# One attention layer with top-2 experts: another order in the first stage and in the drain, gathers that wait tile by tile, and GpSimd scaling and adding the first choices

## The diff under test

- First stage: ScalarE issues the load of the bias column `bk` ahead of Wk and Wq; VectorE takes tile 1's statistics before the first factors; the factors are made in two groups, tiles 0 to 7 on VectorE and 8 to 10 on GpSimd. VectorE sums the bias of matrix 0 over value tiles 3, 4 and 5, that of matrix 1 over 6, 7 and 8. ScalarE turns the second half of w1 of expert 1 before matrix 3's rounding, and sums matrix 3's bias inside the first tile. GpSimd adds the value bias before matrix 3's subtraction.
- Drain: the bias sum of matrix 15 moves behind the last choices, in two halves, and its last half and two subtractions behind `ends_done`. PE splits one product in two around the turning of the last tile. SP's order: the clears go in front of product stores, and SP, not ScalarE, loads the first three blocks' rows, ahead of expert 2's weights. The first block waits for the products of matrix 14 and 15 one by one.
- A table `needs` says for each tile and choice how many blocks must be stored: one matmul more in the last `rank`, which counts the rows of the two last experts tile by tile, and eight table operations on VectorE.
- Gathers wait for `needs` tile by tile. GpSimd weights and adds the first choices (`add_first`), three tiles behind its gathers; VectorE only adds the second ones. The gate weights are made before the blocks.

```diff
@@ -349,7 +354,7 @@
-            t0, n = GROUPS[g]
+            t0, n = FACTORS[g]
@@ -509,24 +514,31 @@
+            load_down(1)
...
-            load_down(1)
             store_product(2 * TILES + 5)
-            load_weights(2)
-            load_down(2)
+            sp.wait_ge(ends_done, 1)
+            clear_ends(0, padded[0])
+            clear_ends(E // 2, padded[1])
...
-            sp.wait_ge(ends_done, 1)
-            clear_ends(0, padded[0])
-            clear_ends(E // 2, padded[1])
+            store_product(2 * TILES + 7)
+            sp.wait_ge(padded[0], 16 * (E // 2))
+            sp.wait_ge(rows_done, 1)
+            sp.wait_ge(scattered, 16 * TOPK * TILES)
+            for i in range(3):
+                row = sp.value_load(at(block_row[0:1, :], i), min_val=0, max_val=E * REGION - P)
+                sp.dma_start(xblk[:, i, :], xs[bass.ds(row, P), :]).then_inc(rows_in[i], 16)
+            load_weights(2)
+            load_down(2)
             load_bias(1)
-            store_product(2 * TILES + 7)
+            store_product(2 * MATS - 2)
             load_bias(2)
+            store_product(2 * MATS - 1)
             store_bias_row(MATS - 1)
-            store_product(2 * MATS - 2)
-            store_product(2 * MATS - 1)
@@ -606,19 +622,20 @@
-            for g in range(1, len(GROUPS)):
-                finish_factors(pool.wait_ge, G, g, pool)
+            finish_factors(pool.wait_ge, G, 1, pool)
...
-            for j in (1, 2, 3):
+            for j in (1, 2):
...
+            matrix_lo(3)
+            sum_lo(3)
@@ -627,12 +644,12 @@
-            sum_lo(MATS - 1)
...
+            sum_lo(MATS - 1)
@@ -664,12 +681,26 @@
+            def add_first(t):
+                n = width(t)
+                pool.wait_ge(gathered[t][0], 16)
+                G.tensor_scalar(picked[:n, t, 0, :], picked[:n, t, 0, :], gates[:n, 0, t:t + 1], None, ALU.mult
+                                ).then_inc(part_added, 1)
+                pool.wait_ge(part_added, 2 * t + 1)
+                G.tensor_tensor(x1[:n, t, :], x1[:n, t, :], picked[:n, t, 0, :], ALU.add).then_inc(part_added, 1)
...
-                done = pool.value_load(table8[0:1, 1, k:k + 1], min_val=1, max_val=BLOCKS)
-                pool.wait_ge(y_out, 16 * done)
-                pool.sem_inc(pool_passed)
                 for t in range(TILES):
+                    if k == 0 and t >= 3:
+                        add_first(t - 3)
+                    if k == 1 and t < 3:
+                        add_first(TILES - 3 + t)
                     n = width(t)
+                    done = pool.value_load(needs[0:1, k, t:t + 1], min_val=1, max_val=BLOCKS)
+                    pool.wait_ge(y_out, 16 * done)
+                    pool.sem_inc(pool_passed)
@@ -723,15 +754,14 @@
+                act.dma_start(wk_raw[:, :, D], bk.rearrange("(k p) -> p k", p=P)).then_inc(wqk_in, 16)
...
-                act.dma_start(wk_raw[:, :, D], bk.rearrange("(k p) -> p k", p=P)).then_inc(wqk_in, 16)
...
-                g = [i for i, (t0, n) in enumerate(GROUPS) if t0 <= t < t0 + n][0]
-                act.wait_ge(factors_done, g + 1)
+                act.wait_ge(factors_done, 1 if t < 2 * PER else 2)
@@ -840,6 +870,8 @@
+                if s == 1:
+                    sum_hi(3)
@@ -861,22 +893,21 @@
+            w1_hi(1, 1, MISC)
             sum_hi(2)
+            keep_product(3)
...
-            keep_product(3)
-            w1_hi(1, 1, MISC)
-            sum_hi(3)
...
-            sum_hi(MATS - 1)
...
+            sum_hi(MATS - 1)
@@ -887,7 +918,6 @@
-            keep_bias_row(LATE + 2, MIX)
@@ -897,13 +927,9 @@
-            act.wait_ge(padded[0], 16 * (E // 2))
...
-            act.wait_ge(rows_done, 1)
             act.wait_ge(scattered, 16 * TOPK * TILES)
-            load_rows(0)
-            load_rows(1)
-            load_rows(2)
@@ -914,6 +940,7 @@
+            keep_bias_row(LATE + 2, MIX)
@@ -936,19 +963,19 @@
-                if s == 0:
+                if s == 1:
                     slot_hi(2)
-                if s == 1:
+                if s == 2:
...
-            def product(o, pairs, inc=None):
+            def product(o, pairs, begins=True, ends=True):
...
-                    last = nc.tensor.matmul(o, a, b, start=n == 0, stop=n == len(m) - 1)
+                    last = nc.tensor.matmul(o, a, b, start=begins and n == 0, stop=ends and n == len(m) - 1)
@@ -1006,13 +1033,16 @@
-            def multiply(j, d):
+            def multiply(j, d, chunks=range(KH)):
...
-                product(ps[:, bank_of(2 * j + d), :],
-                        [(both(w1T[e % 2], slice(None), k, slice(d * P, (d + 1) * P)),
-                          (hi[j % HIS][:, k, :], lo[j % RAWS][:, k, :])) for k in range(KH)]).then_inc(prod_mm, 1)
+                last = product(ps[:, bank_of(2 * j + d), :],
+                               [(both(w1T[e % 2], slice(None), k, slice(d * P, (d + 1) * P)),
+                                 (hi[j % HIS][:, k, :], lo[j % RAWS][:, k, :])) for k in chunks],
+                               begins=0 in chunks, ends=KH - 1 in chunks)
+                if KH - 1 in chunks:
+                    last.then_inc(prod_mm, 1)
@@ -1119,6 +1149,11 @@
+                if last:
+                    pe.wait_ge(chosen_done, TILES + 1)
+                    nc.tensor.matmul(ps[:, bank, 352:352 + TILES * TOPK], ones[:, :],
+                                     late_hot[:, :, :].rearrange("p t k -> p (t k)"), start=True, stop=True)
@@ -1203,8 +1238,9 @@
+            multiply(LATE, 0, range(KH // 2))
             turn_xn2(TILES - 1)
-            multiply(LATE, 0)
+            multiply(LATE, 0, range(KH // 2, KH))
@@ -1253,13 +1289,15 @@
-                        pe.wait_ge(prod_done, 2 * MATS)
+                        pe.wait_ge(prod_done, 2 * MATS - 2 + 2 * s)
...
+                    elif s == 0:
+                        pe.wait_ge(prod_done, 2 * MATS)
@@ -1366,6 +1404,7 @@
+            statistics(1)
@@ -1375,8 +1414,6 @@
-            statistics(1)
-            rough_factors(1)
@@ -1393,7 +1430,7 @@
-                    rough_factors(2)
+                    rough_factors(1)
@@ -1404,14 +1441,17 @@
-                    gather_bias(0)
-                    q_rest(0)
+                    gather_bias(0, (0, 1))
+                if t in (4, 5):
+                    gather_bias(0, (t - 2,))
                 if t == 6:
-                    gather_bias(1, (0, 1))
+                    gather_bias(1, (0,))
...
-                    gather_bias(1, (2, 3))
+                    gather_bias(1, (1, 2))
+                    q_rest(0)
                 if t == 8:
+                    gather_bias(1, (3,))
@@ -1528,8 +1568,6 @@
-                if s == TILES:
-                    gather_bias(MATS - 1)
@@ -1537,15 +1575,15 @@
-            dve.wait_ge(consts, 11)
+            dve.wait_ge(consts, 12)
...
+            w1_rest(1, 1, MISC)
...
-            w1_rest(1, 1, MISC)
@@ -1555,11 +1593,11 @@
-            dve.wait_ge(m_hi, MATS)
-            dve.wait_ge(m_lo, KH * (MATS - 1))
-            last_rest((0, 1))
+            gather_bias(MATS - 1, (0, 1))
...
+            V.tensor_tensor(late_hot[:, :, :], hot_all[:, :, 0, E - 2:E], hot_all[:, :, 1, E - 2:E], ALU.add
+                            ).then_inc(chosen_done, 1)
@@ -1582,6 +1620,10 @@
+            gather_bias(MATS - 1, (2, 3))
+            dve.wait_ge(m_hi, MATS)
+            dve.wait_ge(m_lo, KH * (MATS - 1))
+            last_rest((0, 1))
@@ -1607,7 +1649,6 @@
-            table(V.tensor_copy(table8[:, 1, 0:1], upto[:, E - 2:E - 1]))
@@ -1617,7 +1658,22 @@
-            V.tensor_copy(table8[:, 1, 1:2], upto[:, E - 1:E]).then_inc(tables_done, 1)
+            rows_of = ps[:, SPARE, 352:352 + TILES * TOPK].rearrange("p (t k) -> p k t", k=TOPK)
+            both_passed = passed[:, :, :, :].rearrange("p a b e -> p (a b e)")
+            until = both_passed[:, 0:TOPK * TILES * TILES].rearrange("p (k t u) -> p k t u", k=TOPK, t=TILES)
+            beyond = both_passed[:, 256:256 + TOPK * TILES * TILES].rearrange("p (n u) -> p n u", u=TILES)
+            row_count, block_count = rs[:, 2:4, :], rs[:, 4:6, :]
+            for k in range(TOPK):
+                table(V.tensor_tensor(until[:, k, :, :], tiles_to[:, :, :],
+                                      rows_of[:, k:k + 1, :].broadcast_to([P, TILES, TILES]), ALU.mult))
+            table(V.tensor_reduce(row_count, until[:, :, :, :], AX_X, ALU.add))
+            table(V.tensor_tensor(beyond[:, :, :],
+                                  row_count.rearrange("p k (t a) -> p (k t) a", a=1)
+                                  .broadcast_to([P, TOPK * TILES, TILES]),
+                                  thresholds[:, 0:1, :].broadcast_to([P, TOPK * TILES, TILES]), ALU.is_gt))
+            table(V.tensor_reduce(block_count.rearrange("p k t -> p (k t)"), beyond[:, :, :], AX_X, ALU.add))
+            for k in range(TOPK):
```

(22 more changed lines are left out.)

9 lines of the change are left out of this document (8 added, 1 removed).

## The computation

```python
x = x + attention(layernorm(x), adj, adj, Wq, bq, Wk, bk, Wv, bv)
f = layernorm(x)
probs = softmax(f @ router_w + router_b)
topk_p, topk_i = top_k(probs, 2)           # gates: the two probabilities, not renormalised
h = f @ w1[e] + b1[e]                      # no activation between w1 and wg, wv
gated = silu(h @ wg[e] + bg[e]) * (h @ wv[e] + bv[e])
y = gated @ w2[e] + b2[e]
out = x + sum over the two experts e of gate * y
```

## Where the time went without the edit

| | |
|---|---|
| Median of 3 runs | 471.55 us (470.85 to 473.0) |
| The profiled execution | 470.31 us, span 468.6 us |
| TensorE busy | 395.0 us, 84% of the span |
| VectorE, ScalarE, GpSimd busy | 315.5, 186.7, 253.6 us |
| Mean granted clock of TensorE | 0.936 of full speed |

### Its profile

How to read it: one execution, slowest core, us unless ns; L and a number is a source line. 1 busy time by engine, 2 the same in 40 slices (tenths; PEclk the granted TensorE clock), 3 DMA queues, 4 the chain that set the end, 5 groups by cost and what they waited for, 6 DMA issues and landing times.

```text
span 468.6 us, 8074 instructions
## 1 busy us (share of the span) xinstructions
PE 395.0 (84%) x2271; PEld 338.9 (72%) x2271; DVE 315.5 (67%) x744; ACT 186.7 (40%) x332; POOL 253.6 (54%) x283
## 2 busy tenths in 40 slices
PE   1779979969999999999994928599888899999810
PEld 1668858858899889988883716488777788888710
DVE  4685768268789888988878712766556567776662
ACT  2475654425554554555344513322223233333200
POOL 2354639873396568557765570743875730006482
PEclk9989979979999999999997978979999999999965
DMA  8661554536656674774496793316663621114353
GB/s 260 224 225 46 196 177 164 168 105 195 200 161 198 192 239 151 225 229 122 151 321 185 220 326 131 101 47 226 246 226 124 234 94 59 56 58 124 87 155 93
DMA packets 44861, 78.94 MB, mean 168 GB/s; under 512 B 5278, under 2 KB 25186, under 8 KB 43796
## 3 DMA queue, kind: packets, MB, share of 16 engines
q1 hardware_dynamic: 32484, 64.48, 41.7%
q10 hardware_dynamic: 9712, 8.39, 5.7%
q0 software_dynamic: 2624, 5.56, 4.0%
HBM read 56.13 MB, written 22.29 MB: 167 GB/s over the span
## 4 chain that ended last, share of the span: by engine, by line
PE 57%; DMA 14%; POOL 10%; DVE 7%; issue 5%; ACT 3%; ACTq 2%; DVEq 2%; SPq 1%; POOLq 0%
PE ps L951 25%; PE ps L1243 16%; DMA expert_out<-ysum 7%; PE ps L1141 5%; POOL lo L581 3%; POOL picked L673 3%; PE ps L1143 2%; PE ps L1094 2%; DVE acc L1353 2%; DMA wk_raw<-in_L_gnn_bk 2%; DMA first_row<-in_L_ffn_bv 2%; POOL x L578 2%; PE ps L1275 1%; DMA expert_rows<-zeros 1%; PE ps L999 1%
## 5 line engine op out<-in xcount | busy, mean ns | idle before, releaser
L581 POOL TENSOR_TENSOR lo<-raw,hi 128x512 fp32r<-128x512 f32 x60 | 77.6, 1325 | 64.9 <-DVE acc L1353 60.4
L1243 PE MATMUL ps<-weights,bT_hi 128*128 x232 | 73.8, 400 | 0.0
L951 PE MATMUL ps<-hi,w1T_lo 128*128 128x512 f32 x128 | 56.2, 439 | 5.1 <-DVE w1T_lo L1294 4.5
L1243 PE MATMUL ps<-weights,bT_lo 128*128 x116 | 49.9, 430 | 9.0 <-issue 4.8
L673 POOL DMA_INDIRECT picked<-expert_out,ypos_i x22 | 26.1, 1186 | 55.5 <-DMA expert_out<-ysum 49.4
L951 PE MATMUL ps<-lo,w1T_hi 128*128 128x512 f32 x128 | 53.2, 416 | 0.0
L951 PE MATMUL ps<-hi,w1T_hi 128*128 128x512 f32 x128 | 53.2, 415 | 0.0
L1243 PEld LDWEIGHTS ps<-weights,bT_hi 128*128 128x128 f32 x232 | 44.9, 193 | 7.7
L1141 PE MATMUL ps<-v,pT_hi 128*128 128x256 f32 (+3 forms) x242 | 44.9, 287 | 2.9 <-DVE pT_lo L1294 2.9
L1243 PE MATMUL ps<-weights,gT_hi 128*128 x232 | 42.6, 282 | 0.0
L1353 DVE SCALAR_TENSOR_TENSOR acc<-raw,b1T,acc 128x512 f32<-128x512 f32 x48 | 40.7, 849 | 1.7
(11 more groups left out here) (212 smaller groups left out, 972.2 us busy)
## 6 DMA issues: line engine op xcount, KB each, us to landing
raw<-in_L_ffn_wg SPq DMA_DIRECT2D x8, 1024.0 KB, 6.3
raw<-in_L_ffn_wv SPq DMA_DIRECT2D x8, 1024.0 KB, 6.8
products<-ring SPq DMA_DIRECT2D x28, 256.0 KB, 4.1
landed<-products SPq DMA_DIRECT2D x7, 1024.0 KB, 7.4
adj_sb<-in_adj SPq DMA_DIRECT2D x10, 677.0 KB
bias<-biases SPq DMA_DIRECT2D x8, 640.0 KB, 5.2
w1raw<-in_L_ffn_w SPq DMA_DIRECT2D x8, 512.0 KB, 4.9
landed<-in_L_ffn_w SPq DMA_DIRECT2D x8, 512.0 KB, 4.1
```

The lines of the kernel that those rows point to most:

```text
L581: G.tensor_tensor(lo[j % RAWS][:, k, :], raw[j % RAWS][:, k, :], r32(hi[j % HIS][:, k, :]), ALU.subtract).then_inc(m_lo, 1)
L951: last = nc.tensor.matmul(o, a, b, start=n == 0, stop=n == len(m) - 1)
L1243: last = nc.tensor.matmul(o, stationary[i][:, k, :], part(e, ats[j] + k * width, width), start=n == 0, stop=n == len(m) - 1)
```

## Forecast, written ahead of the run

The tile loop was taken as bound by TensorE, with gains only in stretches with holes. 0 − 8.5 − 5.0 − 6.1 − 12.7 = −32.3 from 470.31 gave 438 us, range 428 to 450.

## Timing with the edit

New time over old: 0.9548, so faster.

The changed kernel takes 449.65 us (median of 4 runs, 449.01 to 451.62) where the kernel before takes 471.2 us in the same comparison: a ratio of 0.9548, with a 95% interval of 0.9503 to 0.9593. It is faster by 21.6 us. The forecast was 438 with a range of 428 to 450; the time lies 0.35 us inside the range's upper edge, 11.7 us above the forecast. The profiled execution has a span of 447.7 us, 20.9 less than before.

The account below looks back on a forecast made before the run.

Parts of the forecast that it names:

- The drain: Tile loop into expert blocks: no wait for the bias row, earlier clears and row loads; −5.0 us, bounds −2.75 and −8.0.
- the gates: Gate weights made before the blocks, in VectorE's idle time, instead of behind block 1; −6.1 us, bounds −4.5 and −7.5.
- the tail: Program's end: gathers tile by tile under the last blocks, GpSimd taking first adds; −12.7 us, bounds −8.8 and −14.
- rival 2: Head gives less: bias sums and GpSimd's adds slow each other, first stage's clock and clears stay late; 445 to 448, chance 0.24.
- rows in later than 273.4 us: Sign of being wrong, at the drain: the first block's rows land later than 273.4 us; forecast was near 269.
- From 60 to 106 us: Earlier w1 turning, and value-bias adds in GpSimd's idle time, shrink TensorE's holes; −8.5 us, bounds −3.5 and −10.1.
- The first stage: Start, up to the first product: GpSimd's subtraction hides earlier loads and reordering; 0 us, bounds −1.5 and +1.5.
- Rival 3: Program's end: gathers and VectorE's adds collide, so the tail gains 3.6 instead of 12.7; 447 us, chance 0.14.
- Rivals 4 and 5: 4: drain's rows land no sooner, 442 us, chance 0.10. 5: gathers hold up blocks' stores, 476.0 us, chance 0.06.

Follow-up runs that it names:

- split kernel: The changed kernel with five value-bias adds on GpSimd ahead of matrix 3's subtraction and six behind it: 442.0 us.
- wait_first: The changed kernel with GpSimd beginning matrix 3's subtraction only when VectorE has done tile 1's scores plus adj: 446.09 us.
- run_break: The changed kernel with GpSimd beginning matrix 4's subtraction only when VectorE has done tile 1's 128x1 add: 442.05 us.
- after: The changed kernel itself, against the kernel before: 449.65 us, ratio 0.9548.
- after_again: The changed kernel once more, unaltered: 449.27 us.
- negmax_scalar: The changed kernel with VectorE's 128x1 add as a tensor_scalar, reading one tensor and a scalar operand: 445.71 us.
- bk_late: The split kernel with the bias column's load behind Wk and Wq again, nothing else of the first stage undone: 438.87 us.
- gates_back: The split kernel with the gate weights behind block 1 again: 448.32 us.
- adds_on_dve: The split kernel with the first choices weighted and added by VectorE behind its blocks, gathers still tile by tile: 444.35 us.

## Looking back

### Why the prediction was right, and where it was off

**Sign and place were right.** The drain, the gates and the tail were each worked out from the rows of the kernel before, and came within 2.1, 0.7 and 0.9 us of their terms. The gates were measured alone at 6.3; that more than half of their time behind block 1 was a wait for GpSimd (5.1 us for 1.9), the prediction did not see. That the time fell inside the range is luck: 21.6 of the 32.3 us forecast came, and the range reaches up to 450 for rivals of which none had this wait (rival 2 comes nearest, below). One of the prediction's own signs of being wrong came, rows in later than 273.4 us (279.78). That mark took the −8.5 ahead of it for granted; the drain itself gave more than forecast.

**The step that failed** is "From 60 to 106 us", and in it the sentence on VectorE's bias sums: "so I give back half a one". I had seen that an operation took up to 1740 ns for a median of 752, and took the longest that the trace showed as the price of one meeting. The rows behind that were meetings with runs that let VectorE in at every change of instruction. The change made another thing, which no row showed: it put GpSimd's eleven adds, five, and five more instructions behind one another, so that in the last ten VectorE was kept out to the end. The victim was not the bias sum I looked at (three of them took 3.41 us), but a 128x1 add behind it that I had not listed. The gain that the step foresaw is there when this is avoided: 6.4 in the split kernel. (The step's lower bound adds up to −3.3, not −3.5; nothing hangs on it.) The sum corrected by this one term, −8.5 to +1.7, gives −22.1 against 20.9 measured.

**Rival 2** named the place and the kind, bias sums and adds slowing each other, and gave 445 to 448: too small, since its bound was again three operations at 1.74. Half of its terms, the late clears and the gates at −4.5, did not come.

**The first stage** was not worth 0. I argued that GpSimd's subtraction hides the earlier loads, and that held: the loads were hidden as a gain. They were not hidden as a loss: `bk` ahead of Wk and Wq delayed Wq, on which all of the stage's work hangs, by 1.5 us, and nothing covers that. The rest of the new stage has a cost of its own: TensorE idled 2.85 us ahead of the first product instead of 0.52, and the product then took 4.5 us at a granted clock of 0.64 instead of 3.0 at 1.00; with `bk` behind again that remains (0.67). What of this reaches the end is not shown. I had costed an earlier issue at nothing without asking what is queued behind it.

**The tail** was right in its sum and off in one piece: the scaling on GpSimd took 0.95 and not 0.45, so that a pair takes 3.4 us, the last landing comes 1.39 us behind VectorE's adds, and −12.7 became −11.8. Leaving the eleven first adds to VectorE, which the prediction priced at 4.4, measured 2.4. Rival 3 (gathers still out when VectorE's adds begin) did come to pass for one gather, which was not blocked but landed 5.71 us after its issue. The gather of 4.84 us that this rival rested on the earlier trace rows ended at 455.02, 0.83 us after VectorE's 17 adds (454.19); the one ahead of it, at 448.62 inside the same adds, took 1.25. So on this side, too, one was held for the whole run and another was not. Rivals 4 and 5 did not: rows landed 6.0 us sooner against their own start of stage, and the blocks, gathers beside them, lost 0.9 us in all.

**What the Trainium skill says** of it: "SBUF — State Buffer", in the section on the two separate sides, states that a VectorE operation with two SBUF inputs and a GpSimd operation that reads SBUF exclude each other at a shared pair of ports: the one that starts first has it for the whole instruction, and the other is blocked. The trace agrees in kind: with one tensor, 0.21 us, with two, 1.2 in the median. It differs in measure: 11.29 us is ten GpSimd instructions, not one. One instruction's wait is what I had priced.

**Open** is what decides between one instruction and the whole run. A pause of GpSimd right ahead of the run let VectorE in (`wait_first`, the tile loop, the second run of `run_break`), and the four cases of lockout (`after`, `after_again`, `negmax_scalar`, the first run of `run_break`) had none. But in `bk_late`, `gates_back` and `adds_on_dve` bias sums were let in without a pause, so the pause alone does not decide. All four held operations were two-input `TENSOR_TENSOR`s; whether one of another kind would have been held in their place, no run tests.

### What to carry to other kernels

When work is moved into an engine's idle time, the idle time was also what let its neighbour through: look for operations of VectorE with two SBUF tensors, however small, that fall into GpSimd's longest unbroken run, and price them at anything from one instruction to the rest of that run. Divide such runs, or make the small operation read one tensor and a scalar. And an issue that moves ahead in a queue costs whatever it pushes back, so ask that first even where the moved thing is free.

### What the runs showed of the hardware

- A 128x1 add on VectorE took 10.61 and 11.29 us beside an unbroken run of ten GpSimd instructions, 5.18 beside one of five, and 0.21 with one tensor and a scalar.
- A 128x88 product of two tensors on VectorE, 0.25 us alone, took 4.51 beside one GpSimd instruction of 4.54.
- On GpSimd, a 128x256 multiplication by a per-row scalar took 0.95 us, and an add of two tensors of that size 0.74: the operation that reads less took longer.

```profile
L688 POOL TENSOR_SCALAR picked<-picked,gates x11: 934/947/959, 390.1 to 425.4; 128x256 f32<-128x256 f32 x10, 74x256 f32<-74x256 f32 x1
```

```profile
L691 POOL TENSOR_TENSOR x<-x,picked x11: 731/739/748, 391.2 to 426.5; 128x256 f32<-128x256 f32 x10, 74x256 f32<-74x256 f32 x1
```
